# Attention scores from high and low fp32r parts, the second batch's keys kept in DRAM, and another order of the work within a unit

## The diff under test

The queries are kept as two fp32r tensors, high and low, and so are the keys; the scores are now a `product` of three passes. The factor of -1/8 on the queries moves into the split of `wq`. The low part of the queries is one more DVE operation per pair (QL), the low parts of the keys are DVE operations in both preparations. In layer 1 only the first batch's keys stay on chip; the second batch's are written to DRAM during the scan and read into the same tensor pair by pair, one block ahead (KL). `room` shrinks from three to two parts, so `Wo` is loaded in the scan stage rather than during layer 0, and shares a staging tensor with `Wq`. All positions in `places` come from new tables.

```diff
+UNIT = (dict(S=-3.3, M=-3.1, E=-2.2, NR=-2.2, NP=-2.1, PT=-0.2, PH=0.4, PL=0.5),
+        dict(S=-3.3, M=-2.9, E=-2.5, NR=-1.5, NP=-2.7, PT=0.2, PH=0.1, PL=0.8))
+PAIR = (dict(Q=-6.8, QE=-6, QL=-6, PV=2.4, OH=2.9, OL=3.3),
+        dict(Q=-6.5, QE=-6, QL=-5.8, PV=3, OH=2.9, OL=3.8))
+QUAD = (dict(WO=3, each=0.9, RD=6.3),
+        dict(WO=2, each=0.9, RD=4.9))
+TILE = (dict(XT=(-8.5, -7.9), XH=(-8, -7.7), XL=(-7.9, -7.8), LD=(-16.7, -15.5), LN=(-14.2, -11.5), LP=(-11.5, -10.5), LR=(2.7, 4.3), BI=(6.7, 9.6)),
+        dict(XT=(-8.7, -8.3), XH=(-8.4, -8.1), XL=(-8, -7.7), LD=(-16.3, -15), SS=(-13.6, -10.6), SD=(-13.8, -10.5), BI=(-3.8, -1.7)))
...
-            add(g - 3.0, "S", k, t)
-            add(g - 2.7, "M", k, t)
-            add(g - 2.4, "E", k, t)
...
+        if layer and k // per_block == BLK_PER_BATCH:
+            add(at - UNITS * per_block + 1.5, "KL", k)
...
-        kbd=sb(f"kbd{tag}", [P, BATCH, pairs, PAIRW], F32),
+        kbd=sb(f"kbd{tag}", [P, BATCH if tag == "0" else 1, pairs, 2, PAIRW], F32R),
...
+def keys_high(nc, x, bias, dst):
+
+    return nc.scalar.activation(dst, x, ACT.Identity, bias=bias)
+
+
+def keys_low(nc, x, bias, dst, high):
+
+    return nc.vector.scalar_tensor_tensor(out=dst, in0=x, scalar=bias, in1=high.bitcast(F32), op0=ALU.add, op1=ALU.subtract)
...
+        sp.dma_start(sto, a["Wo"].rearrange("(k p) n -> p k n", p=P)).then_inc(wo_in, 16)
         sp.wait_ge(split, 2)
         sp.dma_start(stq, a["Wq"].rearrange("(k p) n -> p k n", p=P)).then_inc(wq_in, 16)
+        sp.wait_ge(keys_kept, U)
+        for part in range(2):
+            for half in range(2):
+                sp.dma_start(k_dram[:, :, part, half, :], late[:, :, part, half, :]).then_inc(k_out, 16)
+        sp.wait_ge(k_out, 16 * 4)
...
+        split_after = (3 + 4, 3 + U - 1)
+        for n in early[len(before_ends):]:
+            (keep_keys if n < FIRST_VALUES else keep_values)(n)
+            if n == split_after[0]:
+                dve.wait_ge(wo_in, 16)
+                split_weight(nc, dve, [w[:] for w in l1["wo"]], sto, done)
+            if n == split_after[1]:
+                dve.wait_ge(wq_in, 16)
+                split_weight(nc, dve, [w[:] for w in l1["wq"]], stq, done, scale=-SCALE)
...
+            elif it.kind == "KL":
+                u = n % per_block
+                sp.wait_ge(s["scores_ready"], UNITS * (n - per_block + 1))
+                for e in range(2):
+                    sp.dma_start(head_keys(l, u, e, slice(0, 2), 0).bitcast(F32),
+                                 l["kbd_dram"][HD * e:HD * e + HD, u].rearrange("p s a x -> p s (a x)")).then_inc(keys_in[u], 16)
...
-                nc.tensor.matmul(S[it.nth % 2][:, 0:PAIRW], qt[:, n % QUERIES, P * j:P * j + P],
-                                 l["kbd"][:, batch_of(block_of(n)), n % per_block, :], start=True, stop=True).then_inc(
+                resident = batch_of(block_of(n)) if layer == 0 else 0
+                if layer and j == 0 and block_of(n) == BLK_PER_BATCH:
+                    pe.wait_ge(keys_in[n % per_block], 16 * 2)
+                product(nc, S[it.nth % 2][:, 0:PAIRW], [q[:, n % QUERIES, P * j:P * j + P] for q in qt],
+                        [l["kbd"][:, resident, n % per_block, part, :] for part in range(2)], start=True, stop=True).then_inc(
                     s["scores_ready"], 1)
...
+            elif it.kind == "QL":
+                u = n % per_block
+                dve.wait_ge(s["q_high"], n + 1)
+                nc.vector.scalar_tensor_tensor(out=qt[1][:, n % QUERIES, :], in0=bank_of["Q", n, 0][:, 0:BLOCK],
+                                               scalar=l["nbq"][:, u:u + 1], in1=qt[0][:, n % QUERIES, :].bitcast(F32),
+                                               op0=ALU.add, op1=ALU.subtract).then_inc(s["Q_drained"], 1)
```

More of the change, by code:

```diff
@@ L34 @@
 GAP = 32
-CW = 2 * MAIN + 2 * GAP
+SECOND = MAIN + GAP
+CW = 2 * SECOND
 HD = 64
 PAIRW = 2 * KEYS
-SECOND = MAIN + GAP
-PW = 2 * (SECOND + REM)
+PW = 2 * SECOND
 V_LOW, V_REST, VW = 3 * HD, 6 * HD, 6 * HD + P
@@ L103, in places @@
     for k in range(slots):
+        at = UNITS * k
         for t in range(UNITS):
-            g = UNITS * k + t
-            add(g - 3.0, "S", k, t)
-            add(g - 2.7, "M", k, t)
-            add(g - 2.4, "E", k, t)
[L109 to L119, removed]
+            for kind, off in UNIT[layer].items():
+                add(at + t + off, kind, k, t)
+        for kind, off in PAIR[layer].items():
+            add(at + off, kind, k)
+        if layer and k // per_block == BLK_PER_BATCH:
+            add(at - UNITS * per_block + 1.5, "KL", k)
+    quad = QUAD[layer]
     for h in range(slots // GROUP):
@@ L123, in places @@
             for c in range(GROUP):
-                add(at + 2.4 + GROUP * j + c, "WO", h, GROUP * j + c)
-            add(at + 6.2 + GROUP * j, "RD", h, j)
+                add(at + quad["WO"] + GROUP * j + quad["each"] * c, "WO", h, GROUP * j + c)
+            add(at + quad["RD"] + GROUP * j, "RD", h, j)
     for n in range(NBLK):
@@ L128, in places @@
         for j in range(TILES):
[L129 to L156, removed]
+            for kind, offs in TILE[layer].items():
+                add(at + offs[j], kind, n, j)
+            done = at + UNITS * per_block + quad["RD"] + GROUP * j
+            for kind, off in DONE[layer].items():
+                if kind not in ("U", "UE") or j == TILES - 1:
+                    add(done + off, kind, n, 0 if kind in ("U", "UE") else j)
     put.sort(key=lambda x: x.at)
@@ L213, in build @@
             with ExitStack() as cr:
-                keep["room"] = cr.enter_context(nc.sbuf_tensor("room", [P, 3, KC * 2 * D], F32, side="right"))
+                keep["room"] = cr.enter_context(nc.sbuf_tensor("room", [P, 2, KC * 2 * D], F32, side="right"))
                 with ExitStack() as c0:
@@ L226, in build @@
                         run_layer(nc, cw, sem, 0, keep, l0, a["x"], scratch,
-                                  [a[w].rearrange("(k p) n -> p k n", p=P) for w in ("Wk", "Wv", "Wo")])
+                                  [a[w].rearrange("(k p) n -> p k n", p=P) for w in ("Wk", "Wv")])
                 sb1, _ = makers(nc, c1)
@@ L258, in attention_tensors, with by_batch, head_keys @@
     )
[L261 to L271, removed]
+def keys_high(nc, x, bias, dst):
+    return nc.scalar.activation(dst, x, ACT.Identity, bias=bias)
+def keys_low(nc, x, bias, dst, high):
+    return nc.vector.scalar_tensor_tensor(out=dst, in0=x, scalar=bias, in1=high.bitcast(F32), op0=ALU.add, op1=ALU.subtract)
+def by_batch(x):
+    return x[:, 0:CW].rearrange("p (b k) -> p b k", b=BATCH)[:, :, 0:KEYS]
+def head_keys(l, u, e, part, batch):
+    return l["kbd"][HD * e:HD * e + HD, batch, u, part, KEYS * e:KEYS * e + KEYS]
 def main_values(l, b, first, low):
@@ L288, in scatter_rest, with evacuate_context, context_tile @@
                 yield l["v"][row:row + REM, b, first:first + KC, V_REST + HD * e:V_REST + HD * e + HD], src
-def context_columns(group):
-    return slice(group * MAIN, group * MAIN + (MAIN if group < BATCH else 2 * GAP))
+def evacuate_context(nc, bank, ct, rest, group):
+    if group < BATCH:
+        return nc.scalar.activation(ct[:, :, SECOND * group:SECOND * group + MAIN], bank[:].rearrange("p (k c) -> p k c", k=KC), ACT.Copy)
+    x = bank[:, 0:KC * 2 * GAP].rearrange("p (k c) -> p k c", k=KC)
+    for b in range(BATCH):
+        nc.scalar.activation(ct[:, :, SECOND * b + MAIN:SECOND * (b + 1)], x[:, :, GAP * b:GAP * (b + 1)], ACT.Copy)
+    return nc.scalar.activation(rest[:], x, ACT.Copy)
+def context_tile(ct, rest, group, k):
+    return ct[:, k, SECOND * group:SECOND * group + MAIN] if group < BATCH else rest[:, k, :]
 def context_transposes(nc, bank, src, group, ident):
@@ L300, in context_transposes, with split_weight @@
     return last
-def split_weight(nc, dve, l_pair, src, done):
+def split_weight(nc, dve, l_pair, src, done, scale=None):
     high, low = l_pair
-    nc.vector.tensor_copy(high, src).then_inc(done[0], 1)
+    if scale is None:
+        nc.vector.tensor_copy(high, src).then_inc(done[0], 1)
+    else:
+        nc.vector.tensor_scalar(high, src, scale, None, ALU.mult).then_inc(done[0], 1)
     done[1] += 1
     dve.wait_ge(done[0], done[1])
-    nc.vector.tensor_tensor(low, src, high.bitcast(F32), ALU.subtract).then_inc(done[0], 1)
+    if scale is None:
+        nc.vector.tensor_tensor(low, src, high.bitcast(F32), ALU.subtract).then_inc(done[0], 1)
+    else:
+        nc.vector.scalar_tensor_tensor(out=low, in0=src, scalar=scale, in1=high.bitcast(F32), op0=ALU.mult,
+                                       op1=ALU.subtract).then_inc(done[0], 1)
     done[1] += 1
@@ L319, in prepare_layer0 @@
     NQKV = 3 * KC
-    nat = keep["room"][:, 0:2, :].rearrange("p a (r n) -> p (a r) n", n=D)
+    nat = keep["room"][:].rearrange("p a (r n) -> p (a r) n", n=D)
     g1, b1 = sb("g1_row", [P, D], F32), sb("beta1_row", [P, D], F32)
@@ L398, in _ @@
```

(76 more changed lines are left out.)

36 lines of the change are left out of this document (21 added, 15 removed).

## The program it belongs to

```python
# layer 0
h = x + mha(layernorm(x), layernorm(ctx), W_qkv, W_o)        # 8 heads, 154 keys, scale 1/8
U = (layernorm(h) @ W_in.T + b_in) @ Bmat                     # state of 64
s_t = silu(s_{t-1} @ A.T) + u_t                               # 2048 steps
x1 = h + s @ Cmat + mod
# layer 1
q = (x1 @ Wq + bq).reshape(b, lq, 16, 64)                     # k, v from ctx in the same way
scores = einsum('bqhd,bkhd->bhqk', q, k) / sqrt(64)
scores = where(mask == 0, -inf, scores)
out = einsum('bhqk,bkhd->bqhd', softmax(scores), v) @ Wo + bo + x1
y = layernorm(out, gamma, beta)
```

## Where the time went without the edit

| | us |
|---|---|
| three timed runs | 1343.2, 1346.82, 1346.68 (median 1346.68) |
| the profiled execution | 1346.52, its span 1344.7 |
| PE busy | 1275.0 (95%) |
| DVE, ACT, POOL busy | 799.8, 749.7, 755.0 |
| mean granted clock | 0.979 |
| chain that ended last | PE 54%, DVE 1%, POOL 1% |

### One profiled run, no edit

The page is one execution under the profiler, slowest core; times in us unless marked ns, Lnnn a source line. Parts: engine busy times, 40 slices in busy tenths (PEclk is TensorE's granted clock), DMA queues, the critical chain, the costliest instruction groups (busy, mean ns, idle before and its releaser), DMA issues.

```text
span 1344.7 us, 26775 instructions
## 1 busy us (share of the span) xinstructions
PE 1275.0 (95%) x8011; PEld 1070.2 (80%) x8011; DVE 799.8 (59%) x2660; ACT 749.7 (56%) x2572; POOL 755.0 (56%) x1432
## 2 busy tenths in 40 slices
PE   5879999999999959979999999999999999999996
PEld 3568888888888845448888888888888888888884
DVE  5446666666666545256656666665666666666663
ACT  2446666666666525336556565655565565556552
POOL 4057877877877750024456645654664566456555
PEclk9979999999999978989999999999999999999999
DMA  7034222122121122020001001100000010010000
GB/s 225 2 124 165 72 64 79 48 72 71 51 77 49 50 68 72 0 63 1 9 25 33 9 25 32 33 9 25 33 23 18 25 33 9 25 33 33 9 9 32
DMA packets 37691, 61.73 MB, mean 46 GB/s; under 512 B 9797, under 2 KB 10053, under 8 KB 37549
## 3 DMA queue, kind: packets, MB, share of 16 engines
q1 hardware_dynamic: 31884, 57.80, 13.5%
q10 hardware_dynamic: 5665, 2.22, 0.7%
HBM read 43.23 MB, written 16.78 MB: 45 GB/s over the span
## 4 chain that ended last, share of the span: by engine, by line
PE 54%; DVE 1%; POOL 1%; ACT 0%; issue 0%; POOLq 0%; DVEq 0%; ACTq 0%
PE bank L192 11%; PE bank L193 11%; PE bank L194 11%; PE bank L928 10%; PE bank L936 6%; PE bank L910 2%; PE bank L946 1%; PE bank L947 1%; PE bank L903 1%; POOL ring_l L1145 0%; DVE ring_l L1078 0%; DVE probsT_low_l L1072 0%; POOL ring_l L1135 0%; ACT probs_l L1009 0%; DVE stats_l L1023 0%
## 5 line engine op out<-in xcount | busy, mean ns | idle before, releaser
L1120 POOL TENSOR_TENSOR normed_l<-probs_l,inv_l 128x256 f32<-128x256 f32 x384 | 236.5, 616 | 394.8 <-DVE inv_l L1068 394.4
L992 ACT ACTIVATE probsT_high_l<-bank 128x384 fp32r<-128x384 f32 x384 | 189.3, 493 | 307.8 <-PE bank L936 307.6
L1009 ACT ACTIVATE probs_l<-bank,least_l 128x154 f32<-128x154 f32 x768 | 292.0, 388 | 55.4 <-DVE least_l L1061 36.0
L928 PE MATMUL bank<-kbd,qT_l 128*128 128x308 f32 x768 | 261.4, 422 | 0.4 <-ACT probs_l L1009 0.4
L1072 DVE TENSOR_TENSOR probsT_low_l<-bank,probsT_high_l 128x384 fp32r<-128x384 f32 x384 | 210.2, 547 | 47.8 <-ACT probsT_high_l L992 47.1
L192 PE MATMUL bank<-xT_high_l,wq_high 128*128 128x256 f32 x768 | 233.1, 304 | 3.3 <-DVE xT_low_l L1041 3.3
L194 PE MATMUL bank<-xT_high_l,wq_low 128*128 128x256 f32 x768 | 216.6, 282 | 0.0
L193 PE MATMUL bank<-xT_low_l,wq_high 128*128 128x256 f32 x768 | 216.4, 282 | 0.0
L936 PEld LDWEIGHTS bank<-ident,normed_l 128*128 128x128 f32 x1152 | 149.5, 140 | 77.5 <-issue 7.7
L1061 DVE CUSTOM_DVE_ANT_0 bank<-bank,mask 128x154 f32<-128x154 f32 x512 | 152.7, 340 | 84.1 <-PE bank L928 83.0
L936 PE MATMUL bank<-ident,normed_l 128*128 128x128 f32 x1152 | 188.4, 273 | 0.2 <-POOL normed_l L1124 0.2
(11 more groups left out here) (179 smaller groups left out, 2492.2 us busy)
## 6 DMA issues: line engine op xcount, KB each, us to landing
fresh_l<-in_x_dram SPq DMA_DIRECT2D x32, 256.0 KB, 2.8
ring_l<-in_x_dram SPq DMA_DIRECT2D x32, 256.0 KB, 3.0
x_dram<-out_l SPq DMA_DIRECT2D x32, 256.0 KB, 3.2
ring_l<-x_dram SPq DMA_DIRECT2D x32, 256.0 KB, 2.7
y_dram<-ring_l SPq DMA_DIRECT2D x32, 256.0 KB, 2.0
room<-in_W_qkv_dram SPq DMA_DIRECT2D x3, 1024.0 KB, 13.6
room<-in_Wk_dram SPq DMA_DIRECT2D x1, 2048.0 KB, 8.2
room<-in_Wv_dram SPq DMA_DIRECT2D x1, 2048.0 KB, 8.1
```

What stands on the lines that cost most here:

```text
L928: nc.tensor.matmul(S[it.nth % 2][:, 0:PAIRW], qt[:, n % QUERIES, P * j:P * j + P], l["kbd"][:, batch_of(block_of(n)), n % per_block, :], s ...
L992: nc.scalar.activation(pt[0][:, n % 2, :, P * j:P * j + P], by_chunk(PT[it.nth % 2], 3), ACT.Copy).then_inc(s["pt_high"], 1)
L1009: last = nc.scalar.activation(probs[:, it.nth % PROBS, SECOND * h:SECOND * h + KEYS], S[it.nth % 2][:, KEYS * h:KEYS * h + KEYS], ACT.Exp, ...
L1120: nc.gpsimd.tensor_tensor(y[:, 0:2 * P].rearrange("p (h k) -> p h k", h=2), mains, by.unsqueeze(2).to_broadcast([P, 2, MAIN]), ALU.mult)
```

## Expected

TensorE was taken to bound the kernel wherever the change acts. From 1346.7 us, minus 36.5 for cheaper scores, plus 4 (some 3 scan stage, 1 first preparation), came about 1314 us, range 1303 to 1325 us.

## Measured

The edit saved 2.7% of the run time.

The changed kernel takes 1310.18 us (median of four runs, 1309.21 to 1310.44) where the kernel before takes 1346.75 us in the same comparison: a ratio of 0.9733 with a 95% interval of 0.972 to 0.9745, or 36.6 us less. The forecast was 1314 us.

A forecast was written before the change was run, and what follows sets the result against it.

The forecast's parts named there:

- TensorE bounds the kernel, and every unit's scores are on the path: Both layers: TensorE busy 200.00 of 200 us in layer 1, layer 0 alike; score cost counts in all 384 units.
- 0.52 us becomes 0.425 us, 36.5 us in all: Scores on TensorE: three fp32r passes of 308 columns replace fp32 scores, saving 0.095 us in each of 384 units.
- The splits of the queries on DVE are no bound, and the new order counts as nothing: DVE gains 192 splits, some 80 us, share 62% to about 66% in layer 1; order moves a few us either way.
- The strongest way to the other side: TensorE waiting 0.1 us or more per unit for scores' inputs or banks: about 1352 us; slower had chance 0.04.
- The scan stage grows by some 3 us: Scan stage: two weight splits of 6.7 us each, between keys and values on DVE, may delay its end some 3 us.
- The first preparation loses 1 us: First preparation, before layer 0's scores: may lose 1 us.

## Review

### Why the prediction was right, and where a step of it failed

The main cause of the 36.6 us is the lower price of the scores on TensorE, which is busy without a gap in the steady stretches of both layers. With the new order kept and the scores put back to one fp32 matmul, the kernel took 1343.98 us; with three fp32r passes it takes 1310.18 us. That is 33.8 us for 384 units, 0.088 us each (34.7 us when both are taken as ratios to the kernel before). The new order is not a clear gain in itself: with fp32 scores it stood at 0.9991 of the kernel before (0.9981 to 1.0002). It is what makes the gain to be had: three passes in the old order, with the split of the queries on DVE, took 1341.81 us.

- **TensorE bounds the kernel, and every unit's scores are on the path.** Right. Leaving out one of the three passes took off 54.2 us (one run, 1256.01 us), 0.141 us a unit, the full distance between two starts.
- **0.52 us becomes 0.425 us, 36.5 us in all.** Right in kind, and 8% high: 33.8 us. Where scores stand behind the same output products, in the old order, the median distance from their start to the next is 0.517 us with fp32 and 0.427 us with three passes; 0.090 us in 384 units is 34.6 us, so some 2 of the 2.7 us came from taking the two prices as 0.52 and 0.425. The Trainium skill, "FP8 and Floating Point Precision", section "TensorE Precision Notes", has true FP32 as four passes through the array and a reduced form read from the same four bytes. An estimate by that count, three passes for four at the measured 0.52 us, would be 0.39 us; this case's traces show 0.43, as one fp32r pass of 308 columns takes 0.142 us and not a quarter of 0.52.
- **The splits of the queries on DVE are no bound, and the new order counts as nothing.** This step failed. Only DVE's share was judged. It was forecast as 66% in layer 1 and measured as 71%; the forecast's own figures, 62% and 8 splits of 0.42 us in a block of 46.3 us, make 69%, and a split is recorded at 0.48 us. DVE never is the bound, but the split costs TensorE time on two other paths, which the trace of three passes in the old order shows. First, the split reads the PSUM bank of the queries after ScalarE has, and holds it about 0.5 us longer. A value product that takes one of three banks in turn meets just this bank once a block, and the load of its weights waits 0.62 us. Second, DVE takes its work in order, and in layer 0 a split that waits 0.76 us for ScalarE stands before the sum of the output product; the transposes that need the layer norm of this sum come 0.42 us later, once a block. Three passes in the old order took 1341.81 us; with the split of the queries left out as well, 1319.92 us. So the split costs 21.9 us there, and the old order 31.6 us against the new one. How the 21.9 us divide between the two paths is read from the trace alone. In the new order TensorE has no wait of either kind in the steady stretches.
- **The strongest way to the other side.** It was named as waits of TensorE for the scores' inputs or banks on a busier DVE, 0.1 us or more a unit. Scores did not wait; the value product and the transposes of layer 0 did, in the old order: 1.11 us more than in the changed kernel for a block of 8 units in layer 0, and 0.67 us for a block of 16 in layer 1. So the size was near and the place was wrong, and that it did not come true hung on the new order, which the forecast had counted as nothing.
- **The drains.** Not forecast. The stretch behind the last scores fell from 29.1 to 26.1 us. It is 26.0 to 26.2 us in all the traces with the new tables, with fp32 scores too, and 29.2 us in the two that put back the old table as it was, so the order gives these 3 us. The end of layer 0 fell by as much in the trace of the changed kernel, from 37.7 to 34.7 us; it is 36.4 and 36.5 us in the old order with three passes and 35.1 to 35.4 us in the other runs of the new, so 1 to 2 us of that belong to the order. With fp32 scores the two drains are 2.5 and 2.9 us shorter than before as well, but the scan stage is 1.5 us and the stretch of layer 0's scores 1.1 us longer, which is why the order shows no clear gain as a whole.
- **The scan stage grows by some 3 us.** The trace of the changed kernel shows 3.0 us, 91.2 against 88.2 us, but for another reason than the weight splits on DVE. With only the load of `Wo` held back until the small loads had landed, and the splits left among keys and values, the stage took 88.4 us. The small loads, on which the first context transposes wait, land later when 2 MB stand right behind them: the wait was 4.5 us before, 7.5 in the changed kernel, 4.75 with the load held back. Part of that is scatter, since the five other traces with the early load show waits of 5.3 to 6.6 us and stages of 88.8 to 89.8 us, and the gain in the kernel's time is not clear of noise (1308.09 us, ratio 0.97 to 0.9732 of before, against 0.972 to 0.9745).
- **The first preparation loses 1 us.** Not settled: the first scores start at 82.7 us before and at 82.1 us in the changed kernel, but at 81.5 to 84.4 us in the other traces, whose preparation is the same.

The traces account for the sum: -10.6 and -22.2 us between first and last scores of the two layers, -3.0 and -3.0 in the two drains, +3.0 in the scan stage, -0.7 elsewhere, together -36.5 us. The forecast of 1314 us came near 1310 because the price of the scores was nearly right, and in part by luck: the price was 2.7 us too high, and some 4 to 6 us of shorter drains were not forecast. Above all, the order in the change keeps TensorE free of waits. The same reasoning would have given about 1314 us for the old order too, where the kernel takes 1341.81 us.

What stays open: whether moving only the split of the queries, or only the transposes of the input rows, within the old order would do as well as the new tables. Moving only the value product behind the output product took away nearly all of its wait and brought 46.8 us of waits for the single output bank instead (1381.62 us).

### What to carry to other kernels

On an engine that is busy without a gap, price a change by the distance from start to start of its operations and multiply; this was good to 8%. Take the distance over a whole sequence where neighbours change, since the records can give one operation what they take from the next. For work that goes to another engine, ask not only for that engine's share but for how long the work holds a buffer that rotates, and for what stands behind it in that engine's order. In the old order a split of 0.48 us for each pair, on a DVE that was idle for 2.5 us just before one of them, took back 21.9 of the some 25 us that three passes gain there. Change the order together with the work, and look at which bank each product meets: moving the value product alone by 0.7 us traded its wait for a longer one at another bank.

### What the hardware showed that was not expected

- The first fp32r pass behind transposes has about 0.085 us more to the next start (0.22 instead of 0.142 us at 308 columns in the changed kernel), but the transposes in front of it have as much less: three have 0.25 us to the start of an fp32r pass and 0.33 us to the start of fp32 scores. It is a matter of where the records put the start, not a cost. Behind an fp32 matmul of the scores the pass is not delayed either (0.75 us for scores and a 512-column pass together, 0.52 + 0.23).
- Per column, an fp32r pass costs 0.46 ns (0.142 us for 308) and an fp32 matmul 1.69 ns (0.52 us for 308), a ratio of 3.7.
- Small loads issued just ahead of a 2 MB load on the same queue were waited for 0.5 to 3 us longer: 5.3 to 7.5 us in the six traces with the large load right behind, 4.5 us before and 4.75 us with it held back. The Trainium skill, "DMA: Bandwidth & Descriptors", section "Queues, rings and completion order", says that completion is not first in, first out per issuing engine. One pair of loads in the trace with the large load held back agrees: a load of keys landed 0.09 us ahead of a load of rows issued before it. The delay itself does not bear on that order.
